# Five masks made in the seam as bf16, ten ramps instead of eight, five rests moved to GpSimd

**Trace summary.** The page is one execution under the profiler, slowest core; times in us unless marked ns, Lnnn a source line. Parts: engine busy times, 40 slices in busy tenths (PEclk is TensorE's granted clock), DMA queues, the critical chain, the costliest instruction groups (busy, mean ns, idle before and its releaser), DMA issues.

```text
span 387.1 us, 7538 instructions
## 1 busy us (share of the span) xinstructions
PE 372.5 (96%) x2519; PEld 342.6 (88%) x2519; DVE 342.5 (88%) x775; ACT 255.6 (66%) x528; POOL 130.4 (34%) x142
## 2 busy tenths in 40 slices
PE   7999999999999999999999989999999999989894
PEld 6888889989989999999899978898888898989783
DVE  5899899899896697999999879989987998898894
ACT  2553599989788566798779797223432566467883
POOL 2273021101210142333222010025100399479882
PEclk9999999999999999999999999999999999999999
DMA  7996034334100001100000000000000000010011
GB/s 239 366 382 213 9 86 84 61 68 73 22 3 0 2 2 37 45 1 2 3 0 2 0 3 0 2 1 2 0 2 0 1 17 3 0 56 2 2 54 37
DMA packets 12409, 18.16 MB, mean 47 GB/s; under 512 B 944, under 2 KB 8010, under 8 KB 12372
## 3 DMA queue, kind: packets, MB, share of 16 engines
q1 hardware_dynamic: 10356, 13.50, 10.2%
q0 software_dynamic: 1472, 3.67, 5.1%
q10 hardware_dynamic: 544, 0.52, 0.4%
HBM read 12.10 MB, written 1.39 MB: 35 GB/s over the span
## 4 chain that ended last, share of the span: by engine, by line
PE 64%; DVE 12%; issue 10%; POOL 7%; ACT 5%; DVEq 0%; POOLq 0%; ACTq 0%
PE ps L363 9%; PE ps L364 8%; PE ps L365 8%; PE ps L1744 7%; PE ps L1739 7%; PE ps L1740 6%; PE ps L1657 4%; PE ps L1999 3%; PE ps L2000 3%; POOL raw_a L562 3%; DVE p_lo L1262 2%; POOL raw_b L562 2%; PE ps L1614 2%; DVE s_sb L1247 2%; ACT p_lo L923 1%
## 5 line engine op out<-in xcount | busy, mean ns | idle before, releaser
L1739 PE MATMUL ps<-v_hi,p_hi 128*128 128x258 f32 (+2 forms) x223 | 59.3, 296 | 1.5 <-DVE x_sb L1079 0.7
L1740 PE MATMUL ps<-v_lo,p_hi 128*128 128x258 f32 (+2 forms) x223 | 56.3, 282 | 0.0
L1739 PEld LDWEIGHTS ps<-v_hi,p_hi 128*128 128x128 f32 (+2 forms) x223 | 41.1, 184 | 3.4 <-ACT p_hi L636 0.9
L450 POOL TENSOR_TENSOR mr_all<-mr_all,mhalf 128x4 f32<-128x4 f32 (+1 forms) x12 | 13.5, 1128 | 83.9 <-DVE mr_all L974 83.9
L1740 PEld LDWEIGHTS ps<-v_lo,p_hi 128*128 128x128 f32 (+2 forms) x223 | 41.2, 185 | 0.5
L1061 DVE TENSOR_TENSOR s_sb<-s_sb,ps 128x512 f32<-128x512 f32 (+3 forms) x63 | 38.4, 610 | 0.8 <-PE ps L1726 0.7
L507 POOL TENSOR_TENSOR mid_lo<-adjT_sb,mid_hi 128x512 fp32r<-128x512 f32 (+2 forms) x16 | 21.6, 1347 | 50.5 <-ACT mid_hi L762 50.5
L1744 PE MATMUL ps<-v_hi,p_lo 128*128 128x258 f32 (+2 forms) x223 | 37.0, 284 | 0.9 <-DVE p_lo L1262 0.8
L1744 PEld LDWEIGHTS ps<-v_hi,p_lo 128*128 128x128 f32 (+2 forms) x223 | 29.9, 185 | 1.7 <-DVE p_lo L1262 1.3
L1739 PE MATMUL ps<-big_hi,mid_hi 128*128 128x258 f32 (+1 forms) x110 | 29.2, 297 | 0.4 <-ACT s_sb L785 0.3
L2062 PE MATMUL ps<-big_hi,p_lo 128*128 128x256 f32 (+1 forms) x110 | 28.3, 288 | 0.3 <-ACT p_lo L923 0.3
(11 more groups left out here) (282 smaller groups left out, 1222.4 us busy)
## 6 DMA issues: line engine op xcount, KB each, us to landing
adjT_sb<-in_adjT_dram SPq DMA_DIRECT2D x1, 2816.0 KB, 16.5
adjT_sb<-in_adjT_dram SPq DMA_DIRECT2D x3, 768.0 KB, 10.7
adjT_sb<-in_adjT_dram SPq DMA_DIRECT2D x1, 1815.0 KB, 21.5
counts<-nz POOLq DMA_DIRECT2D x5, 338.5 KB, 3.7
counts<-nz_more POOLq DMA_DIRECT2D x5, 338.5 KB, 3.7
out_dram<-x_sb SPq DMA_DIRECT2D x10, 128.0 KB
x_sb<-in_x_dram SPq DMA_DIRECT2D x2, 256.0 KB, 3.7
x_sb<-in_x_dram SPq DMA_DIRECT2D x1, 512.0 KB, 3.9
```

What stands on the lines that cost most here:

```text
L1739: pe.matmul(out_ap, left_[0][0:k, n % RING, mine], right_[0][0:k, j, 0:cols_], start=(j == 0), stop=False)
L1740: pe.matmul(out_ap, left_[0][0:k, n % RING, mine], right_[1][0:k, j, 0:cols_], start=False, stop=False)
```

**Starting point.**

| | before |
|---|---|
| median of 3 runs | 389.29 us (388.73 to 389.29) |
| profiled execution, its own time | 389.22 us |
| its span in the trace | 387.1 us |
| PE busy (TensorE matmul) | 372.5 us, 96% |
| DVE busy (VectorE) | 342.5 us, 88% |
| ACT busy (ScalarE) | 255.6 us, 66% |
| POOL busy (GpSimd) | 130.4 us, 34% |
| L1247 DVE, masks of the second layer | 33 tiles, median 416 ns, 136.6 to 222.7 us |
| L1262 DVE, rests of the second layer | 33 tiles, mean 737 ns |
| L507 POOL, odd rests of the adjacency | 16 tiles, mean 1347 ns |

**Task.**

```python
# first layer: softmax attention with the adjacency added twice to the scores
a = q @ k.T * scale + adj + adj
x = x + softmax(a) @ v
# second layer
scores = s_left[:, None] + s_right[None, :]
e = where(adj != 0, exp(-leaky_relu(scores, 0.01)), 0.0)
attn = e / (sum(e, axis=1, keepdims=True) + 1e-05)
x_a = attn @ h
x_b = adj @ (x @ W_gcnb) + b_gcnb
x = x + sigmoid(attn_a * x_a + attn_b * x_b)
```

**Change tried.** Five masks (tiles 0 to 4 of the second layer) are written as bf16 to a place of their own during the last five steps of the first layer's loop on VectorE. The ring for masks and ramps holds ten tiles instead of eight, so that nine instead of seven ramps are made before the main loop, and in the loop each is made two steps sooner. The first layer's rests of tiles 3, 7, 11, 15 and 19 are computed on GpSimd, the first four behind the issue of a `count` DMA, the last behind a part of the layer norm and the last `count`.

```diff
-RAMPS = 8
+RAMPS = 10
+AHEAD = 5
+POOL_REST = [3, 7, 11, 15, 19]
+REST0 = 3 * 11 - len(POOL_REST)
...
+            first_sb, far_bf = sb("first_sb", [P, RING * BANK], F32R, early), sb("far_bf", [P, AHEAD * BANK], BF16, early)
         mid_hi = sb("mid_hi", [P, NB * C * P], F32R)
...
         def sum1(n):
-            return s_sb[0:keys(n % NB), 7 + n % RAMPS, 0:CW[n // NB]]
+            k = n % RAMPS
+            t = s_sb[:, 7 + k, :] if k < 8 else (nz, nz_more)[k - 8][:, 0:2 * BANK].bitcast(F32)
+            return t[0:keys(n % NB), 0:CW[n // NB]]
+        def far_mask(n):
+            if n >= AHEAD:
+                return sum1(n)
+            return far_bf[:, n * BANK:(n + 1) * BANK]
...
+        def rest_done(eng, n):
+            if n in POOL_REST:
+                eng.wait_ge(plo_pool, POOL_REST.index(n) + 1)
+            else:
+                eng.wait_ge(plo, n + 1 - sum(k < n for k in POOL_REST))
...
+            def weights_rest(n):
+                pool.wait_ge(pf[0], n + 1)
+                wait(pool, agg[0], n - 2)
+                pool.tensor_tensor(own(p_lo, n), slot(n)[0:rows(n % NB), :], f(own(p_hi, n)),
+                                   ALU.subtract).then_inc(plo_pool, 1)
             for k in range(NB - 1):
                 count(k)
+                if 2 * k - 3 in POOL_REST:
+                    weights_rest(2 * k - 3)
             norm(1, 0)
             count(NB - 1)
+            weights_rest(19)
             norm(1, 1)
...
             def weights_lo(n):
+                if n in POOL_REST:
+                    return
...
+            def mask(n):
+                if n == 0:
+                    dve.wait_ge(s_mm[0], NT)
+                if n >= AHEAD:
+                    wait(dve, e_lo, n - RAMPS + 1)
+                if n == 8:
+                    dve.wait_ge(count_add, 16 * NB)
+                dve.tensor_scalar(far_mask(n), adj_tile(n), 0.0, FAR, ALU.is_equal, ALU.mult).then_inc(masked, 1)
...
+                if 42 <= s < 47:
+                    mask(s - 42)
...
             def ramp(n):
...
-                                         in1=sum1(n), op0=ALU.add, op1=ALU.max).then_inc(ramp_done, 1)
+                                         in1=far_mask(n), op0=ALU.add, op1=ALU.max).then_inc(ramp_done, 1)
...
-            mask(0)
             ramp(0)
             adj_lo(2)
             for n in range(1, 4):
-                mask(n)
                 ramp(n)
             g_lo(8)
             adj_lo(4)
-            mask(4)
             ramp(4)
...
             h1_lo(10)
+            mask(7)
+            ramp(7)
             adj_lo(8)
+            mask(8)
+            ramp(8)
             for k in range(LEAD, NT + LEAD):
```

More of the change, by code:

```diff
@@ L135, in graph_layers_kernel @@
         big_hi, big_lo = sb("big_hi", [P, NB * W], F32R), sb("big_lo", [P, NB * W], F32R)
+        with ExitStack() as early:
+            first_sb, far_bf = sb("first_sb", [P, RING * BANK], F32R, early), sb("far_bf", [P, AHEAD * BANK], BF16, early)
         mid_hi = sb("mid_hi", [P, NB * C * P], F32R)
@@ L321, in graph_layers_kernel @@
         phi, pf, plo, agg = sem("phi"), sems("pf", 2), sem("plo"), sems("agg", 2)
+        plo_pool = sem("plo_pool")
         bv_add, rinv_set = sem("bv_add"), sems("rinv_set", 2)
@@ L683, in lay_left @@
                 act.wait_ge(left_mm, gi + 1)
-                act.wait_ge(plo, 2 * SLOTS + gi + 1)
+                rest_done(act, 2 * SLOTS + gi)
                 bank = item_bank("left", gi)
@@ L923, in w_hi @@
                 act.activation(ring(p_lo, n), full3(n), ACT.Copy).then_inc(phi, 1)
-                act.wait_ge(plo, NT + n)
+                act.wait_ge(plo, REST0 + n)
                 act.activation(ps[0:rows(n % NB), COPY_BANK, 0:CW[n // NB]], full3(n)[0:rows(n % NB), :], ACT.Copy).then_inc(
@@ L1008, in add @@
                 dve.wait_ge(s_mm[0], n + 1)
-                wait(dve, plo, n - SLOTS + 1)
+                if n >= SLOTS:
+                    rest_done(dve, n - SLOTS)
                 if n == 11:
@@ L1240, in adj_lo @@
                 dve.tensor_tensor(own(at[1], n), adj_rows(n, rows(n % NB)), f(own(at[0], n)), ALU.subtract).then_inc(alo, 1)
[L1242 to L1247, removed]
             def ramp(n):
@@ L1252, in ramp @@
                 dve.wait_ge(masked, n + 1)
+                if n == 0:
+                    rest_done(dve, NT - 1)
                 dve.wait_ge(left_set, gi + 1)
@@ L1773, in aggregate0 @@
                     weighted_last("0", n, B0.sums, (p_hi, p_lo), (v_hi[0:KEYS, NB - 1, :], tail_lo[0:96 + ONCE, 0, :]), W,
-                                  lambda: pe.wait_ge(plo, n + 1)).then_inc(agg[0], 1)
+                                  lambda: rest_done(pe, n)).then_inc(agg[0], 1)
                 else:
-                    weighted(n, B0.sums, (p_hi, p_lo), (v_hi, v_lo), W, lambda: pe.wait_ge(plo, n + 1),
+                    weighted(n, B0.sums, (p_hi, p_lo), (v_hi, v_lo), W, lambda: rest_done(pe, n),
                              x_add[0]).then_inc(agg[0], 1)
@@ L2066, in aggregate3 @@
                     add_up(2)
-                pe.wait_ge(plo, NT + n + 1)
+                pe.wait_ge(plo, REST0 + n + 1)
                 if twice:
```

**After the run.** New time over old: 1.0138, so slower.

The changed kernel takes 394.53 us (median of 4, 394.49 to 394.55) against 389.26 us before: the ratio is 1.0138, with a 95% interval of 1.0126 to 1.015. It is 5.3 us slower, where 390.3 us with a range of 387.6 to 392.4 us had been forecast.

What follows compares the result with a forecast made beforehand. TensorE was taken to bound almost the whole stretch, so only its waits count. 389.3 + 1.2 + 0.2 (rests) + 0.5 + 0.4 (ramps) - 1.3 (end) = 390.3 us, range 387.6 to 392.4 us.

Steps and rivals of the forecast that it cites:

- the rests' term: First layer, five rests on GpSimd: tile 15 comes 1.2 us late behind the count DMA, tile 11 adds 0.2 us.
- this gain of VectorE: First layer, tile 11: VectorE gains 0.6 us ahead of the outputs on which TensorE waits; tile put at +0.2 us.
- The masks: Five masks taken out of 136 to 144 us give VectorE about 2.5 us, but it waits more for ScalarE: worth nothing.
- The two extra ramps: Before the second layer's loop: adjacency's rest of tile 8 later, +0.5 us; VectorE's later loop entry, +0.4 us.
- The rest of the adjacency's tile 8: At 153.91 us before, it moves back about 1.1 us; TensorE wants it at 155.04 us: +0.5 us.
- VectorE's later entry into the second layer's loop: VectorE enters over 2 us later, which the first join, at 185 us, may feel: +0.4 us.
- The end: Last steps lose the last two masks and ramps, where TensorE waits 1.05 us for VectorE: -1.3 us, shorter neighbouring waits included.
- The rival: Rests in time, VectorE's lead shortens the first join's 1.3 us wait, end gains: 387.2 us; faster by over 0.2%: 0.3.

**Why the prediction was wrong.**

**The main cause of the result.** The five rests of the first layer's weights, moved to GpSimd, stand in its program behind the issue of a DMA that sums the adjacency's signs. For the first four, that issue waits for a sum that ScalarE makes only after the exponentials; the fifth stands behind a part of the layer norm too. So each rest came late, and TensorE, which goes strictly in order, waited for every one of the five: 1.46, 0.49, 1.34, 1.51 and 0.31 us, 5.1 us together. With the rests moved alone the kernel took 393.8 us against 389.1 us; with the whole change, but each rest ahead of its DMA, it took 388.8 us against 394.5 us for the change as made, and no engine waited for a rest. So the order on GpSimd decides. The slower subtraction (1.29 us instead of 0.68 us) makes no loss by itself; behind the DMA its extra 0.6 us is part of each wait, by estimate 2.6 of the 5.1 us (0.6 us, or the whole wait where that is shorter), which no run separates.

**The failed step: the size of the rests' term.** The prediction saw this mechanism (a rest made behind a DMA issue comes after TensorE wants it), but put the five rests at 1.4 us: 1.2 us for tile 15, 0.2 us for tile 11, and nothing, without a reason, for tiles 3, 7 and 19. Measured were waits of 1.5 us for tile 15 and of 5.1 us for all, and with the rests moved alone 4.7 us of time. Most of it could be read from the trace before, tile by tile. These are its rows for tiles 3, 7 and 11 (start us, us, engine, line):

```profile
60.99 0.86 POOL L484 DMA_DIRECT2D counts<-nz_more  x1 [3.76 <-ACT nz_more L656]
61.64 0.55 PEld L1744 LDWEIGHTS ps<-v_hi,p_lo 128*128 128x128 f32 x4
...
70.80 0.85 POOL L484 DMA_DIRECT2D counts<-nz_more  x1 [4.33 <-ACT nz_more L656]
72.48 0.55 PEld L1744 LDWEIGHTS ps<-v_hi,p_lo 128*128 128x128 f32 x4
...
81.68 0.85 POOL L484 DMA_DIRECT2D counts<-nz_more  x1 [4.93 <-ACT nz_more L656]
83.56 0.54 PEld L1744 LDWEIGHTS ps<-v_hi,p_lo 128*128 128x128 f32 x4
```

The table sets the moment when TensorE loads the rest against the start of the DMA issue plus 0.85 us for the issue and 1.29 us for the subtraction:

| tile | TensorE loads it, before | DMA issue starts, before | rest ready by this sum | late by | wait measured |
|---|---|---|---|---|---|
| 3 | 61.64 | 60.99 | 63.13 | 1.5 | 1.46 |
| 7 | 72.48 | 70.80 | 72.94 | 0.5 | 0.49 |
| 11 | 83.56 | 81.68 | 83.82 | 0.3 | 1.34 |
| 15 | 92.95 | 92.11 | 94.25 | 1.3 | 1.51 |

That is about 3.5 us together (1.49, 0.46, 0.26 and 1.30 us before rounding). The prediction did this sum for tile 15 alone (and by its own rows it gives 1.3 us, not 1.2 us). Tile 19 is not in the table: its rest also stands behind a part of the layer norm, and TensorE waited 0.31 us for it.

For tile 11 the sum falls short by 1.1 us, in two parts. TensorE had waited 0.7 us before for the outputs of the first group, which VectorE writes. With one rest less to make there VectorE was in time, so TensorE came to its own rest 0.6 us sooner than the table has it. The prediction did see this gain of VectorE. The other 0.5 us is VectorE's wait for the rest of tile 7, handed on, as the next paragraph shows.

**VectorE's wait, not foreseen.** The prediction counted TensorE as the only reader of the rests. VectorE waits for them as well, since it may overwrite the slot of a score tile only when its rest is made; it stood still for 2.50, 1.67 and 2.10 us. ScalarE's waits for VectorE's shifted scores rose from 5.2 to 9.9 us. The trace after shows what that costs once. Behind the wait of 1.67 us VectorE makes the shifted scores late, and ScalarE stands for them:

```profile
74.70 0.50 DVE L1043 TENSOR_TENSOR s_sb<-ps,adjT_sb 128x330 f32<-128x330 f32 x1 [1.67 <-POOL p_lo L510]
75.12 0.68 DVE L1092 TENSOR_TENSOR s_sb<-s_sb,ps 128x512 f32<-128x512 f32 x1
...
75.83 0.63 ACT L666 ACTIVATE p_hi<-s_sb 128x512 fp32r<-128x512 f32 x1 [0.99 <-DVE s_sb L1092]
```

The same operation of ScalarE started at 73.16 us before, so ScalarE was now 2.7 us behind while TensorE was 2.1 us behind. The DMA beside tile 11 was issued 2.6 us later than before (84.29 us), 0.5 us more than TensorE's own lag, and the rest behind it came later by that. No run took VectorE's wait away while keeping TensorE's, so this is read from the trace alone. Between the five tiles TensorE fell no further behind: its loads of the rests are 5.7 us later by the five waits and 0.6 us earlier where the wait for the outputs is gone, and the first layer ended 5.0 us later.

**The masks: right.** "Worth nothing" held. With only the five masks made early, in the last steps of the first layer, the kernel took 389.02 us against 389.02 us (ratio 0.9989 to 1.0007), and VectorE waited 6.0 us instead of 3.3 us for ScalarE between 110 and 165 us.

**The two extra ramps: the cost right in kind, the place half wrong.** The rest of the adjacency's tile 8 was put at 0.5 us late, though the rows behind it give 0.65 us (153.91 + 0.68 + 1.1 us against 155.04 us); with only the masks and ramps of the change TensorE waited 0.66 us for it. VectorE's later entry into the second layer's loop was put at 0.4 us, at the first join (where TensorE waits for the sums of the first group); the cost came earlier and larger. The late entry delays the sums of the gates, which free the accumulator banks of the adjacency's sum, and TensorE waited 1.09 us there, where before it had not waited; its wait at the join stayed at 0.6 us. So the loop's first part lost 1.7 us against 0.9 us forecast. The place was tested: with masks and ramps 5 to 8 moved one place up, into VectorE's waits for ScalarE, the kernel took 388.0 us, 1.6 us less than with masks and ramps alone.

**The end: about right.** Forecast were 1.3 us back, because the last masks and ramps are made earlier; the rests that TensorE waited 1.3 us for near the end of the second layer cost it 0.5 us, and 1.1 us came back by 241 us. Masks and ramps together cost 0.5 us (389.6 against 389.1 us), where the prediction had a gain of 0.4 us.

**The rival.** The prediction's way to the other side was 387.2 us: the rests in time, and VectorE's lead from the masks lasting to the first join. It did not come, as the rests came later still. Its first condition is what the turned order made. The kernel then ran 0.3 us under the one before, within the noise (ratio 0.9982 to 1.0001), but 0.8 us under the kernel that has the same masks and ramps and leaves the rests on VectorE (388.8 against 389.6 us, ten runs of each without overlap). So rests in time are worth 0.8 us, and the loss by the ramps hides most of it. The lead from the masks did not last, as the masks alone show, and the join's wait that the rival put at 1.3 us is listed with 0.62 us at TensorE's matmul and 0.80 us at its weight load before. No run has both the turned order on GpSimd and the ramps in VectorE's waits.

The in-order waiting that all this rests on is also in the Trainium skill, "PSUM — Partial Sum Buffer", section "Engine vs sequencer instructions": the queues of ScalarE, VectorE and GpSimd are strictly first in, first out. The traces agree: ScalarE had the data of rest 3 ready at about 59.4 us, while GpSimd stood in front of the DMA issue until 61.05 us and did the subtraction behind it. The Trainium skill, "GPSIMD Engine Reference", section "Key points", has VectorE about twice as fast for elementwise work. The traces agree, with 0.68 us against 1.29 us, and no engine waited for GpSimd's subtraction once the order was turned.

**What to carry to other kernels.**

Work moved to an idle engine goes into that engine's order, and what counts is not its idle share but what stands ahead of it and what that waits for: put a result that another engine needs soon ahead of work that nobody waits for. Do the sum "released, plus what stands ahead, plus the operation, against the first reader" for every moved tile, and list all readers, the one that wants the buffer back included. Look at what a moved operation hands on as well: a buffer that comes free late can delay a third engine. Work put ahead of a loop cost nothing here inside waits; behind the last wait it delayed what came next.

**What the runs showed of the hardware.**

GpSimd was held for 0.82 to 0.91 us by the issue of one DMA of 338.5 KB between two SBUF tensors, and for 0.94 us by one of 195.7 KB, so the operation behind such a DMA starts later by that. A subtraction of 512 columns there is listed with 1.59 us when it follows a DMA issue at once (its row begins within that of the issue, 61.61 against 61.05 + 0.86 us) and mostly with 1.29 us when it doesn't: the difference is overlap in the listing, and the chain of waits gives it 1.30 us from 61.90 us.

A VectorE operation with two inputs in SBUF was longer beside a GpSimd subtraction. With the rests ahead of their DMAs one of 512 columns took 1.22 us instead of 0.68 us; in the change as made one of 330 columns took 2.09 us instead of 0.49 us beside the rest of tile 11 (84.72 to 86.81 us, the subtraction from 84.86 to 86.45 us):

```profile
84.72 2.09 DVE L1084 TENSOR_TENSOR m_sb<-m_sb,s_sb 128x330 f32<-128x330 f32 x1
84.86 1.59 POOL L510 TENSOR_TENSOR p_lo<-s_sb,p_hi 128x512 fp32r<-128x512 f32 x1
```

Operations of VectorE that read one input from PSUM (`s_sb<-s_sb,ps`) kept their 0.68 us beside it.
